# First feed forward of a sandwich block as one run of tile pairs, with the router's exponential taken through tanh

## The chip, the cores and the metric

One core of a Trainium2 chip (trn2). The metric is the device time of one execution in microseconds; the medians are over separate executions, the profile is of one more.

## The reference

Input x is 16 batches of 256 tokens of width 128. Three steps follow each other, each on the layer-normed x:

```
x = x + 0.5 * ffn(layernorm(x))
x = x + attention(layernorm(x))       # 16 heads of 64
x = x + 0.5 * ffn(layernorm(x))

def ffn(x):                            # 64 experts, 128 -> 96 -> 128
    probs = softmax(x @ gate_w.T)
    top_w, top_i = top_k(probs, 8)
    top_w = top_w / sum(top_w)
    out = sum over the 8 experts e of  top_w[e] * (silu(x @ wg[e]) * (x @ wu[e])) @ wd[e]
```

Since the eight weights are divided by their own sum, the softmax needs only exp(logit - largest) at the chosen places, up to a factor that cancels.

## The kernel before

The first feed forward is a block of its own (`first_feed_forward`, L1047 and below), and the change touches nothing else. All data are fp32.

**Routing.** Class `Router` takes one batch (256 tokens, two rows of 128 per partition) through steps spread over the engines. VectorE normalises the tokens into `xr` (`norm`, L92); TensorE transposes them (`turn`, L101) and multiplies by the gate (`logits`, L111); ScalarE copies both out of PSUM (L106, L118); VectorE finds the best eight and a mask (`pick`, L125 to L133); ScalarE takes the exponential (`exp`, L140); TensorE counts places with the mask (`rank`, L147 to L151); VectorE works out the slot of each token in its expert's region (`slots`, L156 to L167) and the weights (`weigh`, L175 to L184). Then GpSimd writes the rows out to DRAM with 16 indirect DMAs (`place`, L195), into the table `placed_group` of the batch's group. `xr` has room for four batches (`XR`), so `norm` of batch r waits until batch r - 4 is placed.

**Groups.** The 16 batches form three groups of 4, 6 and 6. Once a group is counted, `Lists` works out which tile of 128 rows belongs to which expert. The tile lists have 128, 160 and 160 tiles, so the groups have 64, 80 and 80 pairs of tiles, 224 in all: pairs 0 to 63, 64 to 143 and 144 to 223.

**Pairs.** Class `Expert` takes a pair through a pipeline of four stages. TensorE transposes the rows (`turn_x`, L352), multiplies by gate and up (`gate_up`, L368), transposes the product (`turn_h`, L397) and multiplies by down (`down`, L413). ScalarE does four things per pair: L359, the silu at L379, L404 and L421. VectorE makes `h` (L387) with two instructions. At one step of TensorE's loop the stages work on pairs q+3, q+2, q+1 and q. SyncE's queue loads a pair into a ring of ten (`load`, L337) and stores its result (`store`, L345), nine pairs behind the loads (`STORE_BEHIND`). `ys` holds the results of four pairs, so L421 of pair q waits for the store of pair q - 4.

**Order of the work.** Each engine runs a loop written by hand over the three groups. At each group's end the pipeline is run empty, since the loops end at the group's last pair, SyncE issues the last stores, waits for the next list and for all the rows of the next group to be placed, and starts loading:

```
for g, pairs in enumerate(PAIRS_OF):
    sp.wait_ge(lists[g].ready, 1)
    wait_placed(sp, FROM[g + 1])
```

Routing of later batches is woven into the pair loops. The table `ROUTED` maps a pair to the batch whose `norm` starts there; `turn` comes 1 pair later, `logits` 3, `pick` and `exp` 5, `rank` 6, `slots` 7 and `weigh` 8. Batches 0 to 4 are routed before the first pair; batches 5 to 9 start at pairs 0, 10, 20, 30 and 40; batches 10 to 15 at pairs 64, 75, 86, 97, 108 and 119. The next group's list is worked out in six parts over the last 12 pairs of a group (from pairs 52 and 132). VectorE also prepares the gather of each batch's results (`index_y_of`, L1244 to L1257) at three pairs in ten, and in the last group it adds up the gathered rows of six batches every 12 pairs.

Of the kernel before, what the change touches and what calls it, by code (L numbers as in the profile page):

```python
# [8 lines left out]
ALU = mybir.AluOpType  # L9
ACT = mybir.ActivationFunctionType  # L10
# [36 lines left out]
class Router:  # L47


    def __init__(self, nc, sem, tag, ps, shared, index, slot_of, long_rows):  # L50
        self.nc, self.ps, self.index, self.slot_of, self.long_rows = nc, ps, index, slot_of, long_rows
        (self.xs, self.xr, self.stats_s, self.mean_var, self.var_eps, self.rstd_s, self.neg_half, self.xT, self.logits_s, self.best,
         self.neg, self.rest, self.mask, self.exp_s, self.keys, self.sums, self.ident, self.rw, self.strict, self.ones,
         self.dest0) = shared
        def s(name):
            return sem(f"{tag}_{name}")
        self.moments, self.chain, self.var_ready, self.rstd_ready, self.xn_ready = s("moments"), s("chain"), s("var_ready"), s("rstd_ready"), s("xn_ready")
        self.turned, self.xT_ready, self.logits_done, self.logits_taken = s("turned"), s("xT_ready"), s("logits_done"), s("logits_taken")
        self.neg_ready, self.mask_ready, self.exp_done, self.ranked = s("neg_ready"), s("mask_ready"), s("exp_done"), s("ranked")
        self.counted, self.weighed = s("counted"), s("weighed")  # L60
        self.index_ready, self.row_ready = s("index_ready"), s("row_ready")
        self.placed = [s(f"placed{n}_") for n in range(XR)]
# [58 lines left out]
    def pick(self, dve, r):  # L121
# [13 lines left out]
    def exp(self, act, r):  # L135
        act.wait_ge(self.neg_ready, r + 1)
        if r >= 1:
            act.wait_ge(self.weighed, r)
        for s in range(2):
            last = self.nc.scalar.activation(self.exp_s[:, s, :], self.logits_s[:, s, :], ACT.Exp, bias=self.neg[:, s:s + 1])  # L140
        last.then_inc(self.exp_done, 1)
# [29 lines left out]
    def weigh(self, dve, r):  # L171
        nc, at = self.nc, r % XR
        dve.wait_ge(self.exp_done, r + 1)
        weight = self.xr[:, at, :, W_COL:W_COL + E]
        nc.vector.tensor_tensor(weight, self.exp_s[:, :, :], self.mask[:, :, :], ALU.mult).then_inc(self.weighed, 1)  # L175
        dve.wait_ge(self.weighed, r + 1)
# [272 lines left out]
def macaron_block(nc, x, wq, wk, wv, wo, bo, gate_w, expert_w, out):  # L449
# [4 lines left out]
    with ctx:  # L454
# [611 lines left out]
        def first_feed_forward(block):  # L1066
# [12 lines left out]
            LIST_ROOM = 12  # L1079

            def group_of(r):
                return next(g for g in range(len(GROUPS)) if r < FROM[g + 1])

            def routed(g):

                first, stop = (BEFORE if g == 0 else FROM[g + 1]), (FROM[g + 2] if g < LAST else FROM[g + 1])
                count = max(stop - first, 1)
                each = (len(PAIRS_OF[g]) - LIST_ROOM) // count
                return {PAIR_FROM[g] + each * n: first + n for n in range(stop - first)}
# [12 lines left out]
            def _(sp):  # L1102
# [70 lines left out]
            def _(pe):  # L1173
# [10 lines left out]
                pe.wait_ge(experts_in, 16 * 4)  # L1184
                for g, pairs in enumerate(PAIRS_OF):
                    if g >= 1:
                        pe.wait_ge(lists[g].ready, 1)
                    later = lists[g + 1].on_pe(pe) if g < LAST else None
                    for q in range(pairs.start - 3, pairs.stop):
                        expert.on_pe(pe, q, pairs)  # L1190
                        if q - 1 in ROUTED and q - 1 in pairs:
                            router.turn(pe, ROUTED[q - 1])
                        if q - 3 in ROUTED and q - 3 in pairs:
                            router.logits(pe, ROUTED[q - 3])
                        if q - 6 in ROUTED and q - 6 in pairs:
                            router.rank(pe, ROUTED[q - 6])
                        if g < LAST and q in range(LIST_FROM[g] + 1, LIST_FROM[g] + 11, 2):
                            next(later)

            @block.scalar  # L1200
            def _(act):
                act.dma_start(rw[:, :], gate_w).then_inc(rw_in, 16)
                for r in range(BEFORE):
                    router.take_xT(act, r)
                    router.take_logits(act, r)
                    router.exp(act, r)
                for pairs in PAIRS_OF:
                    for q in range(pairs.start - 3, pairs.stop + 1):
                        expert.on_act(act, q, pairs)
                        if q - 2 in ROUTED and q - 2 in pairs:  # L1210
                            router.take_xT(act, ROUTED[q - 2])
                        if q - 4 in ROUTED and q - 4 in pairs:
                            router.take_logits(act, ROUTED[q - 4])
                        if q - 5 in ROUTED and q - 5 in pairs:
                            router.exp(act, ROUTED[q - 5])

            @block.vector
            def _(dve):
# [13 lines left out]
                for _part in lists[0].on_dve(dve, cnt[0], cnt0[0]):  # L1232
                    pass
                router.norm(dve, GROUPS[0], 2)
                router.pick(dve, GROUPS[0])
                router.slots(dve, GROUPS[0], cnt[1])
                router.weigh(dve, GROUPS[0])
                dve.wait_ge(lists[0].ready, 1)
# [19 lines left out]

                for g, pairs in enumerate(PAIRS_OF):
                    if g >= 1:  # L1260
                        dve.wait_ge(lists[g].ready, 1)
                    later = lists[g + 1].on_dve(dve, cnt[g + 1], cnt0[g + 1]) if g < LAST else None
                    for q in range(pairs.start - 2, pairs.stop):
                        expert.on_dve(dve, q, pairs)
                        if q in ROUTED and q in pairs:
                            router.norm(dve, ROUTED[q], 2)
                        if q - 5 in ROUTED and q - 5 in pairs:
                            router.pick(dve, ROUTED[q - 5])
                        if q - 7 in ROUTED and q - 7 in pairs:
                            r = ROUTED[q - 7]  # L1270
                            router.slots(dve, r, cnt[group_of(r)])
                        if q - 8 in ROUTED and q - 8 in pairs:
                            router.weigh(dve, ROUTED[q - 8])
                        j, o = divmod(q - pairs.start, 10)
                        if o == 5 and q in pairs and j < GROUPS[g]:
                            finding = index_y_of(FROM[g] + j, g)
                        if o in (5, 7, 9) and q in pairs and j < GROUPS[g]:
                            next(finding, None)
                        if g < LAST and q in range(LIST_FROM[g], LIST_FROM[g] + 12, 2):
                            next(later, None)  # L1280
                        j, o = divmod(q - pairs.start + 1, FOLD_EVERY)
                        if g == LAST and o == 0 and 1 <= j <= FOLDS_BEFORE:
                            dve.wait_ge(g_in[(j - 1) % 2], 2 * TOP_K * 16 * ((j - 1) // 2 + 1))
                            folding = fold_rows(dve, j - 1, rows_of[:, (j - 1) % 2, :, :, :], folded, 3 * (j - 1), combined)
                        if g == LAST and 1 <= j <= FOLDS_BEFORE and o < 4:
                            next(folding, None)

# [145 lines left out]
```

## Time and profile before

| | us |
|---|---|
| median of 3 runs | 1757.08 |
| lowest, highest | 1756.32, 1758.01 |
| the profiled execution, its own time | 1761.77 |
| span of its profile | 1760.0 |

| engine | busy us | share of the span |
|---|---|---|
| TensorE matmul | 1401.5 | 80% |
| VectorE | 1033.7 | 59% |
| ScalarE | 1046.5 | 59% |
| GpSimd | 1112.5 | 63% |

The first feed forward takes about the first 570 us, attention the middle, and the last feed forward begins near 1240 us. The shares are means over these stages, which have different limits; what counts here is read from the first stage alone. Rows of DMA instructions (DMA_INDIRECT on POOL, SPq rows) show the issue, and the data land later.

### The profile page before, as it was taken

Reading aid. Unit: us, or ns where it says so; the run is one execution under the profiler, and the core shown is the slowest. Engines: PE = TensorE matmul, PEld = TensorE weight load, DVE = VectorE, ACT = ScalarE, POOL = GpSimd, SP = SyncE. Lnnn points to the kernel's source line nnn. Section 1 sums busy time; section 2 is a strip of 40 time slices with the busy share of each in tenths; the row PEclk is TensorE's granted clock in tenths of the full one; section 3 lists DMA queues with packets and bytes.
Section 4 is the critical chain, followed back from the end, with each engine's and each line's share of the span. In section 5 each row is a group of like instructions: output and inputs, shape, how many; then the busy total and the mean of one; then the engine's idle time right before and its main releaser. Section 6 shows DMA issues by size and latency. Waiting matters only on the chain.

```text
span 1760.0 us, 38548 instructions
## 1 busy us (share of the span) xinstructions
PE 1401.5 (80%) x9699; PEld 1131.0 (64%) x9699; DVE 1033.7 (59%) x4280; ACT 1046.5 (59%) x3169; POOL 1112.5 (63%) x1171
## 2 busy tenths in 40 slices
PE   1248989898997999999999999999467777777737
PEld 0137878887886666676666766677256666666635
DVE  4325545553443788888988898888533333333325
ACT  0028857775765777777777777777235544455520
POOL 5766735677770527676767676643657777777750
PEclk9999989998998999999999999999679999899969
DMA  9967867787886602121212121111154444444438
GB/s 376 386 211 224 245 186 217 232 245 200 227 226 178 207 19 64 57 66 59 64 59 66 57 64 59 52 40 40 62 153 136 139 134 137 134 138 139 131 112 358
DMA packets 255858, 259.59 MB, mean 147 GB/s; under 512 B 34080, under 2 KB 230816, under 8 KB 253088
## 3 DMA queue, kind: packets, MB, share of 16 engines
q1 hardware_dynamic: 212496, 166.86, 31.7%
q0 software_dynamic: 43008, 90.25, 15.6%
q8 instruction: 90, 1.47, 0.4%
q14 instruction: 120, 0.98, 0.2%
q10 hardware_dynamic: 144, 0.03, 0.0%
HBM read 126.45 MB, written 130.55 MB: 146 GB/s over the span
## 4 chain that ended last, share of the span: by engine, by line
PE 24%; DVE 16%; issue 10%; POOL 9%; DMA 6%; ACT 2%; SPq 1%; DVEq 0%; POOLq 0%; ACTq 0%
POOL y_rows L1324 7%; PE bank L778 5%; PE bank L766 4%; PE bank L788 4%; DMA y_rows<-ys,e_index 4%; PE bank L799 4%; DVE neg_max L974 4%; DVE prob L984 3%; PE bank L759 2%; DMA parts<-y_rows 2%; PE bank L808 2%; POOL placed_rows L195 2%; PE bank L368 1%; DVE rows_of L574 1%; DVE ctxT L992 1%
## 5 line engine op out<-in xcount | busy, mean ns | idle before, releaser
L1324 POOL DMA_INDIRECT y_rows<-ys,e_index x320 | 310.0, 969 | 112.5 <-issue 77.7
L195 POOL DMA_INDIRECT placed_group<-xr,index x256 | 246.7, 964 | 142.0 <-issue 77.0
L195 POOL DMA_INDIRECT placed_rows<-xr,index x256 | 259.7, 1015 | 117.6 <-issue 73.7
L387 DVE SCALAR_TENSOR_TENSOR z_e_h<-bank,z_xg,z_e_silu 128x96 f32<-128x96 f32 x448 | 121.3, 312 | 248.8 <-ACT z_e_silu L379 233.7
L883 ACT ACTIVATE prob<-bank,neg_max 128x256 f32<-128x256 f32 x512 | 237.0, 472 | 31.0 <-DVE neg_max L974 29.9
L368 PE MATMUL bank<-expert_s,z_e_xT 128*128 x896 | 197.0, 344 | 14.7 <-ACT z_e_xT L359 7.5
L974 DVE TENSOR_REDUCE neg_max<-bank 128x2 f32<-128x512 f32 x256 | 174.4, 682 | 27.1 <-PE bank L778 27.0
L706 POOL DMA_INDIRECT rows_of<-y_group,index_y x160 | 153.8, 962 | 46.9 <-issue 46.0
L984 DVE TENSOR_SCALAR prob<-prob,row_inv 128x256 f32<-128x256 f32 x512 | 168.2, 370 | 9.0
L891 ACT ACTIVATE probT<-bank 128x512 f32<-128x512 f32 x256 | 153.4, 599 | 31.3 <-PE bank L788 16.0
L788 PE MATMUL bank<-ident,prob 128*128 128x128 f32 x1024 | 163.6, 283 | 5.7 <-DVE prob L984 1.4
L1372 DVE SCALAR_TENSOR_TENSOR e_match<-xg,match 128x8 f32<-128x8 f32 x320 | 53.7, 223 | 191.0 <-DMA y_rows<-ys,e_index 182.1
L368 PEld LDWEIGHTS bank<-expert_s,z_e_xT 128*128 128x128 f32 x896 | 146.4, 197 | 28.5 <-issue 27.7
L368 PE MATMUL bank<-expert_s,e_xT 128*128 x640 | 146.4, 355 | 6.2 <-issue 5.8
L788 PEld LDWEIGHTS bank<-ident,prob 128*128 128x128 f32 x1024 | 111.3, 141 | 56.3 <-issue 40.7
L397 PE MATMUL bank<-ident,e_h 128*96 128x128 f32 x320 | 69.1, 300 | 98.1 <-DVE e_h L387 97.9
L778 PE MATMUL bank<-qk 64*128 64x256 f32 x1024 | 145.7, 403 | 0.0
L413 PE MATMUL bank<-expert_s,z_e_hT 96*128 x896 | 140.3, 279 | 3.3 <-ACT z_ys L421 3.3
L799 PE MATMUL bank<-probT,v_s 128*64 128x256 f32 x1024 | 139.6, 394 | 0.0
L413 PEld LDWEIGHTS bank<-expert_s,z_e_hT 96*128 96x128 f32 x896 | 119.7, 194 | 5.6 <-issue 4.5
L352 PE MATMUL bank<-ident,z_xg 128*128 128x128 f32 x448 | 90.9, 285 | 39.3 <-DMA z_xg<-placed_group 28.9
L387 DVE SCALAR_TENSOR_TENSOR e_h<-bank,xg,e_silu 128x96 f32<-128x96 f32 x320 | 82.6, 311 | 64.7 <-ACT e_silu L379 53.7
(238 smaller groups left out, 3214.9 us busy)
## 6 DMA issues: line engine op xcount, KB each, us to landing
z_xg<-placed_group SPq DMA_DIRECT2D x448, 96.0 KB
xg<-placed_rows SPq DMA_DIRECT2D x320, 104.0 KB
y_group<-z_ys SPq DMA_DIRECT2D x224, 128.0 KB
placed_group<-zeros SPq DMA_DIRECT2D x3, 6144.0 KB, 19.8
parts<-y_rows SPq DMA_DIRECT2D x16, 1024.0 KB, 20.6
expert_s<-in_expert_w SPq DMA_DIRECT2D x4, 2560.0 KB
placed_rows<-zeros SPq DMA_DIRECT2D x1, 6656.0 KB
y_rows<-ys,e_index POOLq DMA_INDIRECT x320
```

The source lines that it names most:

```text
L195: self.nc.gpsimd.indirect_dma_start(out=table, out_offset=bass.IndirectOffsetOnAxis(ap=self.index[:, r, s, k:k + 1], axis=0), in_=self.xr[ ...
L368: last = self.nc.tensor.matmul(self.gu_ps[q % 2][:, n * GU:(n + 1) * GU], self.xT[:, q % 2, n * P:(n + 1) * P], flat[:, bass.ds(at[n], GU) ...
L387: last = self.nc.vector.scalar_tensor_tensor(out=self.h_s[:, q % 2, n, :], in0=self.gate_of(q)[:, n, F:GU], scalar=self.xg[:, (2 * q + n) ...
L413: last = self.nc.tensor.matmul(self.y_ps[q % 2][:, n * D:(n + 1) * D], self.hT[0:F, q % 2, n * P:(n + 1) * P], flat[:, bass.ds(at + GU, D) ...
L706: nc.gpsimd.indirect_dma_start(out=rows_of[:, j % 2, s, k, :], out_offset=None, in_=y_group[g], in_offset=bass.IndirectOffsetOnAxis(ap=ind ...
L778: last = nc.tensor.matmul(score_ps(2 * p + hh)[:, qt * SEQ:(qt + 1) * SEQ], qk[r, p, 0, qt * P:(qt + 1) * P], qk[r, p, 1, :], start=True, ...
L788: last = nc.tensor.transpose(turn_ps[:, kt * SEQ + qt * P:kt * SEQ + (qt + 1) * P], prob[:, h % PROB_SLOTS, qt, kt * P:(kt + 1) * P], iden ...
L799: last = nc.tensor.matmul(ctx_ps[r:r + DH, 0:SEQ], v_s[:, kt, h * DH:(h + 1) * DH], probT[:, h % 4, kt, :], start=(kt == 0), stop=(kt == 1))
L883: last = nc.scalar.activation(prob[:, h % PROB_SLOTS, qt, :], score_ps(h)[:, qt * SEQ:(qt + 1) * SEQ], ACT.Exp, bias=neg_max[:, h, qt:qt + ...
L974: nc.vector.tensor_reduce(neg_max[:, h, :], score_ps(h)[:, :].rearrange("p (t k) -> p t k", k=SEQ), AX.X, ALU.max, negate=True).then_inc(m ...
L984: last = nc.vector.tensor_scalar(prob[:, h % PROB_SLOTS, qt, :], prob[:, h % PROB_SLOTS, qt, :], row_inv[:, h, qt:qt + 1], None, ALU.mult)
L1324: nc.gpsimd.indirect_dma_start(out=y_rows, out_offset=bass.IndirectOffsetOnAxis(ap=e_index[:, c // IDX_GROUP % IDX_SLOTS, c % IDX_GROUP:c ...
```

## The change

- The three pair loops of each engine become one loop over 224 pairs. TensorE and VectorE wait for a list two pairs ahead of its first tile, inside the run; the pipeline is not emptied.
- SyncE stores up to seven pairs before the new group, then waits for the list and the placed rows, and catches up on the stores at the second and fourth pair of the group.
- Six batches instead of five are routed before the first pair. `ROUTED` is a fixed table: batches 6 to 15 start at pairs 0, 9, 18, 27, 36, 60, 70, 82, 94 and 106. The lists start at pairs 45 and 115 instead of 52 and 132.
- In this block the router's exponential is exp(y) = (1 + tanh(y/2)) / (1 - tanh(y/2)): ScalarE takes Tanh where it took Exp, and `weigh` on VectorE forms the quotient. The last feed forward's router (`long_rows`) keeps Exp.

```diff
-        nc.vector.tensor_scalar(self.neg[:, :], self.best[:, :, 0], -1.0, None, ALU.mult).then_inc(self.neg_ready, 1)
+        nc.vector.tensor_scalar(self.neg[:, :], self.best[:, :, 0], -1.0 if self.long_rows else -0.5, None, ALU.mult).then_inc(self.neg_ready, 1)
...
+                last = self.nc.scalar.activation(self.exp_s[:, s, :], self.logits_s[:, s, :], ACT.Tanh, bias=self.neg[:, s:s + 1], scale=0.5)
...
+            half_tanh, below = self.exp_s, self.rest
+            nc.vector.tensor_scalar(below[:, :, :], half_tanh[:, :, :], -1.0, 1.0, ALU.mult, ALU.add).then_inc(self.ratio, 1)
+            nc.vector.scalar_tensor_tensor(out=weight, in0=half_tanh[:, :, :], scalar=1.0, in1=self.mask[:, :, :], op0=ALU.add, op1=ALU.mult)
+            dve.wait_ge(self.ratio, 2 * r + 1)
+            nc.vector.reciprocal(below[:, :, :], below[:, :, :]).then_inc(self.ratio, 1)
+            dve.wait_ge(self.ratio, 2 * r + 2)
+            nc.vector.tensor_tensor(weight, weight, below[:, :, :], ALU.mult).then_inc(self.weighed, 1)
...
-            BEFORE = GROUPS[0] + 1
+            BEFORE = GROUPS[0] + 2
...
-            ROUTED = {q: r for g in range(len(GROUPS)) for q, r in routed(g).items()}
-            LIST_FROM = [PAIR_FROM[g + 1] - LIST_ROOM for g in range(LAST)]
+            ROUTED = dict(zip((0, 9, 18, 27, 36, 60, 70, 82, 94, 106), range(BEFORE, BATCH)))
+            LIST_FROM = (45, 115)
+            ALL_PAIRS = range(PAIR_FROM[-1])
+            HEAD_START, CAUGHT_UP = 7, 2 * (STORE_BEHIND - 7)
...
+                stored = 0
                 for g, pairs in enumerate(PAIRS_OF):
+                    while g and stored <= pairs.start - HEAD_START:
+                        expert.store(sp, stored, PAIR_FROM[g - 1], y_group[g - 1])
+                        stored += 1
                     sp.wait_ge(lists[g].ready, 1)
                     wait_placed(sp, FROM[g + 1])
                     for q in pairs:
                         expert.load(sp, q, placed_group[g], SHORT_ROW)
-                        if q - STORE_BEHIND in pairs:
-                            expert.store(sp, q - STORE_BEHIND, pairs.start, y_group[g])
-                    for q in pairs[-STORE_BEHIND:]:
-                        expert.store(sp, q, pairs.start, y_group[g])
+                        if stored <= q - STORE_BEHIND or (g and q - pairs.start < CAUGHT_UP and (q - pairs.start) % 2):
+                            of = g if stored >= pairs.start else g - 1
+                            expert.store(sp, stored, PAIR_FROM[of], y_group[of])
+                            stored += 1
...
+                later = [a_list.on_pe(pe) for a_list in lists[1:]]
+                for q in range(-3, ALL_PAIRS.stop):
+                    if q + 2 in PAIR_FROM[1:-1]:
+                        pe.wait_ge(lists[PAIR_FROM.index(q + 2)].ready, 1)
+                    expert.on_pe(pe, q, ALL_PAIRS)
```

**ScalarE, the first batch routed inside the pair loop.** `r_exp` is the router's exponential, `z_e_silu` the pair's silu. Before:

```order
L421 ACTIVATE z_ys<-bank 128x256
L140 ACT_TABLE_LOAD
L140 ACTIVATE r_exp<-r_logits,r_neg 128x64 x2
L359 ACTIVATE z_e_xT<-bank 128x256
L379 ACT_TABLE_LOAD
L379 ACTIVATE z_e_silu<-bank 128x192
```

Now (its line numbers are those of the changed file):

```order
L437 ACTIVATE z_ys<-bank 128x256
L147 ACTIVATE r_exp<-r_logits,r_neg 128x64 x2
L375 ACTIVATE z_e_xT<-bank 128x256
L395 ACTIVATE z_e_silu<-bank 128x192
L420 ACTIVATE z_e_hT<-bank 96x256
```

Both table loads are gone here, and at each later batch of the block; one load stands ahead of the first silu.

**SyncE's queue at the end of the first group.** `z_xg` are loads, `y_group` stores, and `z_list_1` is the second group's list. Before:

```order
L337 DMA z_xg<-placed_group 128x192
L345 DMA y_group<-z_ys 128x2x128 x10
L325 TENSOR_LOAD z_list_1
L337 ISA
L337 DMA z_xg<-placed_group 128x192
```

Now:

```order
L353 DMA z_xg<-placed_group 128x192
L361 DMA y_group<-z_ys 128x2x128 x4
L341 TENSOR_LOAD z_list_1
L353 ISA
L353 DMA z_xg<-placed_group 128x192
```

Six stores of the old group that stood ahead of the first load of the new one now come behind it.

**VectorE, the weights of a batch.** `z_e_h` is the pair's product. Before:

```order
L387 SCALAR_TENSOR_TENSOR z_e_h<-bank,z_xg,z_e_silu 128x96
L175 TENSOR_TENSOR xr<-r_exp,r_mask 128x2x64
L177 TENSOR_REDUCE r_sums<-xr 128x2
L179 TENSOR_SCALAR r_sums<-r_sums 128x2
```

Now:

```order
L403 SCALAR_TENSOR_TENSOR z_e_h<-bank,z_xg,z_e_silu 128x96
L186 TENSOR_SCALAR r_rest<-r_exp 128x128
L187 SCALAR_TENSOR_TENSOR xr<-r_exp,r_mask 128x2x64
L189 RECIPROCAL r_rest<-r_rest 128x128
L191 TENSOR_TENSOR xr<-xr,r_rest 128x2x64
L193 TENSOR_REDUCE r_sums<-xr 128x2
L195 TENSOR_SCALAR r_sums<-r_sums 128x2
```

Three instructions over 128 columns are added between one pair's product and the next, L186, L187 and the RECIPROCAL at L189.

## Rows read from the trace of the kernel before

**Rows 1.** Windows; columns: stretch, length, each engine's busy us, clock, DMA share, GB/s

```profile
117.00:241.00 124.00, 111.82 (x821) 101.40 (x820) 65.47 (x292) 95.88 (x283) 85.14 (x89) 1.00 0.79 231
241.00:250.00 9.00, 3.57 (x13) 2.53 (x14) 1.42 (x7) 1.15 (x3) 0.00 (x0) 0.66 0.54 153
...
417.00:558.00 141.00, 130.37 (x940) 120.39 (x939) 64.51 (x224) 97.81 (x312) 82.82 (x86) 0.98 0.80 217
...
268.00:271.00 3.00, 3.00 (x13) 2.87 (x13) 1.88 (x9) 1.17 (x4) 0.00 (x0) 0.50 0.54 153
540.00:560.00 20.00, 17.91 (x133) 16.37 (x131) 8.26 (x26) 13.79 (x46) 0.00 (x0) 1.00 0.60 169
```

**Rows 2.** Timeline, batches 2 to 9; start, us, engine, line, operation, names, [idle before <-releaser]

```profile
64.18 0.42 DVE L184 TENSOR_SCALAR xr<-xr,r_sums 128x64 f32<-128x64 f32 x2
...
106.39 0.96 POOL L195 DMA_INDIRECT placed_group<-xr,index  x1 [0.30 <-issue]
...
126.64 0.96 POOL L195 DMA_INDIRECT placed_group<-xr,index  x1 [0.30 <-issue]
139.83 0.96 POOL L195 DMA_INDIRECT placed_group<-xr,index  x1 [12.23 <-DVE xr L184]
...
239.83 1.07 POOL L195 DMA_INDIRECT placed_group<-xr,index  x1 [0.30 <-issue]
```

**Rows 3.** Timeline: first transpose of group 1, then the change from group 1 to group 2

```profile
112.63 0.66 PE L352 MATMUL bank<-ident,z_xg 128*128 128x128 f32 x2 [24.34 <-DMA z_xg<-placed_group]
...
242.28 0.24 DVE L290 CAST z_list<-z_l_left 128x160 int32<-128x160 f32 x1
243.81 2.97 SPq L337 DMA_DIRECT2D z_xg<-placed_group  x6
...
246.42 0.45 PE L352 MATMUL bank<-ident,z_xg 128*128 128x128 f32 x1 [4.83 <-issue]
```

**Rows 4.** Timeline, the change from group 2 to group 3

```profile
408.97 0.25 DVE L290 CAST z_list<-z_l_left 128x160 int32<-128x160 f32 x1
...
410.20 2.97 SPq L337 DMA_DIRECT2D z_xg<-placed_group  x6
```

**Rows 5.** ScalarE's silu in four stretches: count, ns min/median/max, first and last start

```profile
L379 ACT ACTIVATE z_e_silu<-bank x77: 330/330/348, 255.6 to 404.5; 128x192 f32<-128x192 f32 x77
...
L379 ACT ACTIVATE z_e_silu<-bank x5: 330/330/331, 404.5 to 422.9; 128x192 f32<-128x192 f32 x5
...
L379 ACT ACTIVATE z_e_silu<-bank x7: 330/330/348, 148.6 to 161.5; 128x192 f32<-128x192 f32 x7
...
L379 ACT ACTIVATE z_e_silu<-bank x4: 330/330/330, 431.0 to 435.6; 128x192 f32<-128x192 f32 x4
```

**Rows 6.** Groups of ScalarE, 117 to 560 us: count, busy, mean ns, idle before

```profile
L140 ACT ACT_TABLE_LOAD x11 | 14.1, 1283 | 0.2
```

**Rows 7.** Timeline of ScalarE around one batch's exponential

```profile
149.45 1.28 ACT L140 ACT_TABLE_LOAD   x1
...
151.62 1.28 ACT L379 ACT_TABLE_LOAD   x1
...
152.91 0.33 ACT L379 ACTIVATE z_e_silu<-bank 128x192 f32<-128x192 f32 x1
```

**Rows 8.** Timeline around the weights of the same batch

```profile
159.04 0.54 DVE L387 SCALAR_TENSOR_TENSOR z_e_h<-bank,z_xg,z_e_silu 128x96 f32<-128x96 f32 x2
...
159.63 0.17 PEld L397 LDWEIGHTS bank<-ident,z_e_h 128*96 128x96 f32 x2 [0.25 <-DVE z_e_h L387]
```

**Rows 9.** Three VectorE lines: count, ns least/median/most

```profile
L133 DVE TENSOR_SCALAR r_mask<-r_rest x32: 226/227/730, 13.0 to 1258.1; 128x128 bf16<-128x128 f32 x32
...
L979 DVE TENSOR_SCALAR row_inv<-row_sum x256: 149/158/690, 581.3 to 1241.4; 128x2 f32<-128x2 f32 x128
...
L981 DVE RECIPROCAL row_inv<-row_inv x256: 165/166/168, 581.5 to 1241.5; 128x2 f32<-128x2 f32 x128
```

**Rows 10.** Waits for DMA from 422 to 556 us: us in total, times, longest

```profile
ACT z_ys L421 <- DMA y_group<-z_ys: 11.5, 18, 1.5
```

More of the change, by code:

```diff
@@ L60, in __init__ @@
         self.counted, self.weighed = s("counted"), s("weighed")
+        self.ratio = None if long_rows else s("ratio")
         self.index_ready, self.row_ready = s("index_ready"), s("row_ready")
@@ L139, in exp @@
         for s in range(2):
-            last = self.nc.scalar.activation(self.exp_s[:, s, :], self.logits_s[:, s, :], ACT.Exp, bias=self.neg[:, s:s + 1])
+            if self.long_rows:
+                last = self.nc.scalar.activation(self.exp_s[:, s, :], self.logits_s[:, s, :], ACT.Exp, bias=self.neg[:, s:s + 1])
+            else:
+                last = self.nc.scalar.activation(self.exp_s[:, s, :], self.logits_s[:, s, :], ACT.Tanh, bias=self.neg[:, s:s + 1], scale=0.5)
         last.then_inc(self.exp_done, 1)
@@ L1120, in _ @@
                         expert.load(sp, q, placed_group[g], SHORT_ROW)
-                        if q - STORE_BEHIND in pairs:
-                            expert.store(sp, q - STORE_BEHIND, pairs.start, y_group[g])
-                    for q in pairs[-STORE_BEHIND:]:
-                        expert.store(sp, q, pairs.start, y_group[g])
+                        if stored <= q - STORE_BEHIND or (g and q - pairs.start < CAUGHT_UP and (q - pairs.start) % 2):
+                            of = g if stored >= pairs.start else g - 1
+                            expert.store(sp, stored, PAIR_FROM[of], y_group[of])
+                            stored += 1
+                for q in range(stored, ALL_PAIRS.stop):
+                    expert.store(sp, q, PAIR_FROM[LAST], y_group[LAST])
                 for n, count in enumerate(sent_by(PAIR_FROM[-1])):
@@ L1184, in _ @@
                 pe.wait_ge(experts_in, 16 * 4)
[L1185 to L1198, printed above, removed]
+                later = [a_list.on_pe(pe) for a_list in lists[1:]]
[3 more added lines that the diff above has]
+                    expert.on_pe(pe, q, ALL_PAIRS)
+                    if q - 1 in ROUTED:
+                        router.turn(pe, ROUTED[q - 1])
+                    if q - 3 in ROUTED:
+                        router.logits(pe, ROUTED[q - 3])
+                    if q - 6 in ROUTED:
+                        router.rank(pe, ROUTED[q - 6])
+                    for n in range(LAST):
+                        if q in range(LIST_FROM[n] + 1, LIST_FROM[n] + 11, 2):
+                            next(later[n])
             @block.scalar
@@ L1206, in _ @@
                     router.exp(act, r)
[L1207 to L1215, printed above, removed]
+                for q in range(-3, ALL_PAIRS.stop + 1):
+                    expert.on_act(act, q, ALL_PAIRS)
+                    if q - 2 in ROUTED:
+                        router.take_xT(act, ROUTED[q - 2])
+                    if q - 4 in ROUTED:
+                        router.take_logits(act, ROUTED[q - 4])
+                    if q - 5 in ROUTED:
+                        router.exp(act, ROUTED[q - 5])
             @block.vector
@@ L1233, in _ @@
                     pass
[L1234 to L1237, printed above, removed]
+                for r in range(GROUPS[0], BEFORE):
+                    router.norm(dve, r, 2)
+                    router.pick(dve, r)
+                    router.slots(dve, r, cnt[1])
+                    router.weigh(dve, r)
                 dve.wait_ge(lists[0].ready, 1)
@@ L1257, in index_y_of @@
                     nc.vector.tensor_copy(index_y[:, j, :, :], y_best[:, :, :]).then_inc(y_index_ready, 1)
[L1259 to L1286, printed above, removed]
@@ new lines, in _ @@
+                later = [lists[n].on_dve(dve, cnt[n], cnt0[n]) for n in range(1, len(GROUPS))]
+                for q in range(-2, ALL_PAIRS.stop):
+                    if q + 2 in PAIR_FROM[1:-1]:
+                        dve.wait_ge(lists[PAIR_FROM.index(q + 2)].ready, 1)
+                    expert.on_dve(dve, q, ALL_PAIRS)
+                    if q in ROUTED:
+                        router.norm(dve, ROUTED[q], 2)
+                    if q - 5 in ROUTED:
+                        router.pick(dve, ROUTED[q - 5])
+                    if q - 7 in ROUTED:
+                        r = ROUTED[q - 7]
+                        router.slots(dve, r, cnt[group_of(r)])
+                    if q - 8 in ROUTED:
+                        router.weigh(dve, ROUTED[q - 8])
+                    for n in range(LAST):
+                        if q in range(LIST_FROM[n], LIST_FROM[n] + 12, 2):
+                            next(later[n], None)
+                    if q < 0:
+                        continue
+                    g = next(g for g, pairs in enumerate(PAIRS_OF) if q in pairs)
+                    j, o = divmod(q - PAIR_FROM[g], 10)
+                    if o == 5 and j < GROUPS[g]:
+                        finding = index_y_of(FROM[g] + j, g)
+                    if o in (5, 7, 9) and j < GROUPS[g]:
+                        next(finding, None)
+                    j, o = divmod(q - PAIR_FROM[g] + 1, FOLD_EVERY)
+                    if g == LAST and o == 0 and 1 <= j <= FOLDS_BEFORE:
+                        dve.wait_ge(g_in[(j - 1) % 2], 2 * TOP_K * 16 * ((j - 1) // 2 + 1))
+                        folding = fold_rows(dve, j - 1, rows_of[:, (j - 1) % 2, :, :, :], folded, 3 * (j - 1), combined)
+                    if g == LAST and 1 <= j <= FOLDS_BEFORE and o < 4:
+                        next(folding, None)
```

10 lines of the change are left out of this document (3 added, 7 removed).

## The prediction, made before the change was run

> **What bounds the kernel now.** The changed block is the first third of the span, so I read windows of it first. In a stretch with pairs, TensorE's matmuls are busy 111.8 of 124 us and again 130.4 of 141 us; ScalarE 95.9 of 124 [rows 1]. Four undisturbed silus start 4.6 us apart from first to last, 1.54 us a pair [rows 5]: TensorE sets that pace, with ScalarE close behind, and VectorE has about half of it free. GpSimd's placements and the stores lie beside it until something waits for them.
>
> Then the two changes of group. At the first, TensorE is busy 3.6 of 9 us and the granted clock averages 0.66 [rows 1]. The last list value is made at 242.5, the first load leaves at 243.81, the first transpose starts at 246.42 [rows 3]. GpSimd issued the group's last placement at 239.83 [rows 2]. So list and placed rows come nearly together there, and taking away one alone gives little. At the second change the list ends at 409.2 and the load leaves at 410.20 [rows 4]; the placements of that group are earlier, so only the run-out and the list's late start hold it.
>
> Who holds GpSimd? Its placements stand 1.266 us apart (139.83 to 239.83, 79 steps), but it idled 12.23 us before batch 5 for that batch's weights [rows 2]. That gap is what routing one more batch ahead fills.
>
> Last, each batch routed among the pairs. ScalarE loads a table at 149.45 and one at 151.62, 1.28 us each; the silu that follows waits until 152.91 [rows 7]. Seven silus around it take 12.9 us, six steps, where 1.54 each would be 9.2 [rows 5]. There are 11 such batches, with 22 loads [rows 6] (the loads of the other line have the same count).
>
> **Term 1, the first change of group.** Batch 5 is now ready when batch 4's last placement is issued at 126.64. Batches 5 to 9 follow without a gap (6 is ready near 141 us, when GpSimd wants it near 148; each later one is earlier still against its turn), so the last placement is at 126.64 + 80 x 1.266 = 227.9. From last placement to first transpose the trace has 6.2 us (106.39 to 112.63) and 6.6 (239.83 to 246.42) [rows 2, 3]; with 6.4 the second group's first transpose is at 234.3, 12.1 us earlier than now. The pairs would reach it near 225.5, since they also lose five batches' table loads: they stand some 9 us. So the first group's table loads and everything saved before pair 64 are worth nothing in themselves; GpSimd is next. Six stores go behind the loads, and ScalarE would feel it only at pair 62's copy of y, which itself comes after the wait. The clock falls in that wait as it does now. From first transpose to pair 67's silu the trace has 9.2 us, 246.42 to 255.6 [rows 3, 5]. There three pairs were already done at the restart; after the change they are still in the pipeline, at the low clock, and I add 2.2 us for them (less than the 4.6 of three pairs, since their first stages are done). Pair 67's silu then starts at 234.3 + 11.4 = 245.7. **Gain 9.9 us.**
>
> **Term 2, the body of the second group**, silus 67 to 143, now 148.9 us [rows 5].
> - Six batches' table loads go. Of the 3.7 us excess above, ranking, weights and the other router work would stay; 1.8 is the low end, 2.9 the high end, and I take 2.1: gain 12.6.
> - Three times after such a stall the clock was at 0.50 for 3.4 us, as from 268 to 271 us [rows 1]. Half of 3.4 is the most that costs; I take 1.0 each: gain 3.0.
> - One batch fewer is turned and multiplied here (10 has moved ahead, half of 11's work too): gain 1.5, bounded by 0 and the excess of about 2 that a batch has without tables.
> - Five weighings fall here, each with three more VectorE instructions: L133 is an instruction over 128 columns, 0.23 us [rows 9], and two of the three should cost 0.23 to 0.31. Of a 128-column reciprocal there is no row. From below it costs as L133, 0.23; from above, 165 against 149 ns for two columns [rows 9] is 8 ns a column, or 1.2 us. I take 1.0, near the upper end, since that is the only row of this operation. So 1.5 us more per batch. What waits behind it is the next pair's product: it already starts at 159.04, 0.5 late, and TensorE waits 0.25 for it [rows 8]. The free time is used up, so nearly all lies on the path: loss 7.5 (ends 4 and 9).
> - The second list's last part, some ten dependent VectorE steps in 3.1 us, fell in the run-out; now it stands between two products: loss 2.5 with the rest of the list.
>
> Sum: 12.6 + 3.0 + 1.5 - 7.5 - 2.5 = **gain 7.1 us.**
>
> Two rules of the Trainium skill speak to this term. Rows first: the two loads are 1283 ns each and the idle before 11 of them is 0.2 us in all [rows 6]. The page "ScalarE: Activation LUTs", section "What ACT_TABLE_LOAD costs", adds a drain of about 1.38 us to each load; by it a batch would give back 5.3 us (estimate), and the time would be near 1711. And on the reciprocal, for which only two columns are shown [rows 9]: "VectorE: DVE Perf Modes", section "First, the fixed hardware budget", says it is an iterative divide with a repeat count of 8; taken as eight cycles a column it speaks against this change, with about 1.1 us (estimate) for 128 columns, and the sum would move by 0.5 us.
>
> **Term 3, the second change of group.** Silus 143 to 147 now take 18.4 us [rows 5]. GpSimd finishes batch 15 near 355 us, and pair 144's load is wanted near 375, so placement no longer holds it. Four pairs at 1.54 and a register load of 0.4 make 6.6. The load, however, waits on SyncE for the store of pair 137, whose result is copied just behind the silu of pair 140, while TensorE wants pair 144 just ahead of the silu of 143: three pairs, 4.6 us, less about 1.1 at either end, leave 2.4. It takes 1.0 to 1.3 us from list to issue and 2.6 to landing [rows 3, 4], with the store ahead of it. That is a stand of 2.0 us (ends 0 and 5). 18.4 - 8.6 = **gain 9.8 us.**
>
> **What stays.** Routing batch 5 ahead costs nothing: TensorE stood 24.34 us before its first transpose [rows 3]. Batches 0 to 3 are weighed 1.5 us slower; GpSimd's queue covers them. Its narrowest margin is batch 2, whose weights end at 64.6 [rows 2], while its placements begin at 106.39 - 31 x 1.266 = 67.1. The third group and all after it are untouched and only start earlier. GpSimd's gathers begin about 50 us earlier against the folds.
>
> **Sum.** 9.9 + 7.1 + 9.8 = 26.8 us. The profiled execution took 1761.8, so it would take 1735.0; the median of the runs is 4.7 lower, 1757.1 - 26.8 = 1730.3, which I give as **1730**.
>
> **Rivals.**
> - *Data set the pace (slower).* DMA share is 0.79 to 0.80 with pairs and placements or gathers, and 0.60 with pairs alone [rows 1]. If the denser run makes loads or stores late, each pair pays. ScalarE already waits 11.5 us for stores in the third group [rows 10]. The point is 0.17 us on each of the 160 pairs behind the first group: that eats 26.8. At 0.25 us the time is 1730 + 40 = 1770, or 1757 + 13. Against it: 13 pairs instead of 11.5 in 20 us bring the share to about 0.9, and the longest of those waits is 1.5 us. Chance 0.04.
> - *The second change does not close.* Pair 144's load lands 5 us late and the clock falls to 1.2 GHz as it does now, another 4 us: 1730 + 7 = 1737, with a dear weighing on top 1741. For it: loads wait behind stores that wait for the pipeline itself. Chance 0.19.
> - *The tables were worth more.* At the whole excess, 3.7 us a batch, six give 9.6 more: 1720. For it: ScalarE is nearly as full as TensorE [rows 1], so what it loses it hardly regains. Against: the 3.7 holds router work that stays. By the drain of the page named above it would be this way and further. Chance 0.15.
> - *The change doesn't feed GpSimd:* batch 5 or 6 comes late, the 12 us idle stays, and the heavier weighing is paid: 26.8 - 12.1 - 10 leaves 1752 to 1757. Chance 0.02 for a result within the noise.
> - The forecast itself: 0.60.
>
> **Numbers.** The fast end adds tables at 2.9 (4.8 us), weighing at its low end (3.5) and no stand at 144 (2.0): about 1720, and the third rival reaches there, so 1719. The slow end adds weighing 1.5, tables 1.8, the second rival's 7 and some of the first: 1743. Differences below 0.2% (3.5 us) can't be told from none here. Faster 0.94, same 0.02, slower 0.04.
>
> **What would show it.** Right: two table loads in the block; placements without a gap from 107 to about 249 us, batch 9's last near 228; the second group's first transpose near 234 after a stand of about 9 us; silu gaps of 4.35 us gone; a RECIPROCAL near 1.0 us on 128 columns and TensorE waiting for the product after it; silus 67 to 143 in about 142 us; 2 us of idle at pair 144. Wrong: a gap in the placements, a stand at 144 with a clock of 0.50, waits for loads or stores in all windows, or an attention stage of another length.

## The result, and the profile after

The changed kernel takes 1745.38 us (median of 5 runs, 1742.96 to 1746.18), the kernel before 1756.48 beside it. The ratio is 0.9933, 95% interval 0.9918 to 0.9948: by it 11.8 us faster, where 26.8 were forecast, and outside the stated range. Run again later beside the kernel before, it gave 0.9952 (0.9938 to 0.9966).

The profiled execution took 1744.61 us, span 1742.9. Between the two profiles lie 17.1 us of span; the profile of before happened to be 5 us above its own median, this one at it. So places are read from the profiles, and what an edit is worth from the ratios.

First, a window of the changed kernel in the first group (columns as in [rows 1]):

```profile
118.00:232.00 114.00, 102.08 (x744) 92.37 (x743) 66.41 (x290) 74.96 (x246) 86.65 (x90) 0.99 0.81 238
```

ScalarE has come down from 77% to 66% of the first group, VectorE has gone up from 53% to 58%, and TensorE stays at 90%, as in [rows 1]. Nothing was won there. ScalarE's silu, first and last start (before in [rows 5] for pairs 67 and later):

```profile
L395 ACT ACTIVATE z_e_silu<-bank x63: 316/331/333, 117.5 to 241.5; 128x192 f32<-128x192 f32 x63
...
L395 ACT ACTIVATE z_e_silu<-bank x76: 317/331/332, 252.4 to 395.8; 128x192 f32<-128x192 f32 x76
```

Silus 0 to 62, the whole first group, take 124.0 us. The same of the kernel before:

```profile
L379 ACT ACTIVATE z_e_silu<-bank x63: 330/330/348, 116.9 to 237.1; 128x192 f32<-128x192 f32 x63
```

So 120.1 us have become 124.0, although ten of its table loads are gone. GpSimd did what was forecast. Its timeline, against [rows 2]: batch 4's last placement, batch 5's first, batch 9's last:

```profile
127.07 0.96 POOL L211 DMA_INDIRECT placed_group<-xr,index  x1 [0.30 <-issue]
128.33 0.96 POOL L211 DMA_INDIRECT placed_group<-xr,index  x1 [0.30 <-issue]
...
228.66 0.96 POOL L211 DMA_INDIRECT placed_group<-xr,index  x1 [0.30 <-issue]
```

The idle of 12.23 us is gone and batch 9 is placed 11.2 us earlier. But nobody waits for it: the timeline of the first change of group, beside [rows 3], shows another holder.

```profile
235.17 0.24 DVE L306 CAST z_list<-z_l_left 128x160 int32<-128x160 f32 x1
...
240.85 2.72 SPq L353 DMA_DIRECT2D z_xg<-placed_group  x4
...
244.22 0.44 PE L368 MATMUL bank<-ident,z_xg 128*128 128x128 f32 x2 [2.14 <-DMA z_xg<-placed_group]
```

The rows are placed near 232 (where nothing else holds it, in e3, e5, e7 and e10, the load leaves 3.3 to 4.0 us after the last placement) and the list is done at 235.4. The load still leaves only at 240.85, behind the store of pair 57, and TensorE stands: it waits 2.14 us for the new group's first rows. Where the first group's time went shows at one batch's weights (timeline, beside [rows 8]):

```profile
139.16 0.42 DVE L200 TENSOR_SCALAR xr<-xr,r_sums 128x64 f32<-128x64 f32 x2
...
139.49 0.54 DVE L403 SCALAR_TENSOR_TENSOR z_e_h<-bank,z_xg,z_e_silu 128x96 f32<-128x96 f32 x2
...
140.08 0.17 PEld L413 LDWEIGHTS bank<-ident,z_e_h 128*96 128x96 f32 x2 [1.09 <-DVE z_e_h L403]
```

The weights run without a gap from 136.80 to 139.58 on VectorE, and TensorE's weight load idles 1.09 us for the product behind them, where it idled 0.25 before. The new reciprocal over 128 columns, by its line (count, ns least/median/most):

```profile
L189 DVE RECIPROCAL r_rest<-r_rest x16: 944/945/952, 15.4 to 347.0; 128x128 f32<-128x128 f32 x16
```

All profiles in one table, us between starts of silus (worked out from every silu of each trace). The rest of the span, from silu 223 to the end, is 1199.8 to 1202.6 in all of them, before included.

| kernel | start of silu 0 | 0 to 62 | 62 to 67, first change | 67 to 142 | 142 to 147, second change | 147 to 223 |
|---|---|---|---|---|---|---|
| before | 116.9 | 120.1 | 18.5 | 147.6 | 19.7 | 135.0 |
| changed | 117.5 | 124.0 | 11.0 | 143.3 | 10.6 | 136.1 |
| changed, again | 118.0 | 124.8 | 11.1 | 142.9 | 11.2 | 135.1 |
| e1 Exp back | 116.9 | 125.1 | 11.0 | 149.7 | 10.7 | 137.2 |
| e2 tanh alone | 117.6 | 116.8 | 20.6 | 145.0 | 18.9 | 136.0 |
| e3 no quotient | 117.3 | 116.0 | 11.3 | 142.3 | 10.6 | 135.1 |
| e4 head start 9 | 117.2 | 124.7 | 8.6 | 142.8 | 8.0 | 138.3 |
| e9 index moved | 117.1 | 121.4 | 8.5 | 142.6 | 8.4 | 136.4 |
| e10 quotient moved | 117.5 | 118.1 | 9.5 | 141.2 | 9.2 | 134.6 |
| e6 six results | 117.2 | 125.3 | 8.6 | 143.7 | 8.0 | 138.1 |
| e7 no quotient, 9 | 116.6 | 117.9 | 10.9 | 140.3 | 8.4 | 136.3 |
| e8 list in parts | 117.7 | 120.6 | 10.2 | 142.8 | 9.1 | 138.4 |
| e5 both, lists too | 117.6 | 114.4 | 13.1 | 141.0 | 11.6 | 134.0 |
| e12 groups 4, 5, 7 | 117.0 | 113.1 | 9.8 | 142.5 | 9.2 | 135.1 |

The two profiles of the changed kernel differ by up to 1.0 us in a stretch, so a difference of 1 us in this table proves nothing.

### The profile page after: what moved, and what is told of

Its sections match the earlier page's. It is cut to its first block, busy times and chain, and to the rows that moved or that the text cites. A ratio compares the mean times of both kernels' runs of the same rounds, so it can differ in the third digit from the quotient of the medians.

```text
span 1742.9 us, 38575 instructions
## 1 busy us (share of the span) xinstructions
PE 1396.4 (80%) x9699; PEld 1126.6 (65%) x9699; DVE 1054.4 (60%) x4328; ACT 1021.1 (59%) x3147; POOL 1112.4 (64%) x1171
## 4 chain that ended last, share of the span: by engine, by line
PE 24%; DVE 16%; issue 10%; POOL 9%; DMA 6%; ACT 2%; SPq 1%; DVEq 0%; POOLq 0%; ACTq 0%
POOL y_rows L1343 7%; PE bank L794 5%; PE bank L782 4%; DMA y_rows<-ys,e_index 4%; PE bank L804 4%; PE bank L815 4%; DVE neg_max L990 4%; DVE prob L1000 3%; PE bank L775 2%; DMA parts<-y_rows 2%; POOL placed_rows L211 2%; PE bank L824 2%; PE bank L384 1%; DVE rows_of L590 1%; DVE ctxT L1008 1%
## 5 line engine op out<-in xcount | busy, mean ns | idle before, releaser
L211 POOL DMA_INDIRECT placed_rows<-xr,index x256 | 259.8, 1015 | 117.6 <-issue 73.9
L384 PE MATMUL bank<-expert_s,z_e_xT 128*128 x896 | 191.3, 337 | 11.6 <-DVE z_e_h L403 4.9
L722 POOL DMA_INDIRECT rows_of<-y_group,index_y x160 | 153.7, 961 | 46.9 <-issue 46.0
L384 PEld LDWEIGHTS bank<-expert_s,z_e_xT 128*128 128x128 f32 x896 | 142.5, 193 | 23.4 <-issue 23.0
L384 PE MATMUL bank<-expert_s,e_xT 128*128 x640 | 148.9, 360 | 6.6 <-issue 5.6
L1184 POOL DMA_INDIRECT rows_of<-y_group,index_y x96 | 92.6, 964 | 53.9 <-issue 27.7
L384 PEld LDWEIGHTS bank<-expert_s,e_xT 128*128 128x128 f32 x640 | 113.3, 211 | 13.9 <-issue 13.8
```

The costliest lines, as they stand in the source:

```text
L211: self.nc.gpsimd.indirect_dma_start(out=table, out_offset=bass.IndirectOffsetOnAxis(ap=self.index[:, r, s, k:k + 1], axis=0), in_=self.xr[ ...
L384: last = self.nc.tensor.matmul(self.gu_ps[q % 2][:, n * GU:(n + 1) * GU], self.xT[:, q % 2, n * P:(n + 1) * P], flat[:, bass.ds(at[n], GU) ...
L722: nc.gpsimd.indirect_dma_start(out=rows_of[:, j % 2, s, k, :], out_offset=None, in_=y_group[g], in_offset=bass.IndirectOffsetOnAxis(ap=ind ...
```

## The experiments

Each was compared with the kernel before on its own chip, whose medians were 1755.5 to 1757.3; 0.001 of the ratio is 1.76 us.

**e1: the single run alone.** Exp as before, no quotient.

```diff
-                last = self.nc.scalar.activation(self.exp_s[:, s, :], self.logits_s[:, s, :], ACT.Tanh, bias=self.neg[:, s:s + 1], scale=0.5)
+            last = self.nc.scalar.activation(self.exp_s[:, s, :], self.logits_s[:, s, :], ACT.Exp, bias=self.neg[:, s:s + 1])
```

> The changed kernel (1745) with Exp in place of tanh and its quotient, one run of pairs kept. Theory A (VectorE took the place of ScalarE: the quotient costs the pairs about as much as the table loads did, and the gain is the single run): 1745 to 1751, table loads back and silu gaps of 4.3 us with them. Theory B (the tables give the gain, as the forecast had it, and the single run gives almost nothing): 1753 to 1758.

1750.31, ratio 0.9963 (0.9950 to 0.9975).

**e2: tanh alone**, in the kernel before, with the same quotient.

```diff
+                last = self.nc.scalar.activation(self.exp_s[:, s, :], self.logits_s[:, s, :], ACT.Tanh, bias=self.neg[:, s:s + 1], scale=0.5)
```

> The kernel before (1756.5) with tanh and the quotient, everything else as before. Theory A: 1751 to 1758, since what ScalarE gives back VectorE takes, and GpSimd's idle of 12 us before batch 5 stays. Theory B: 1740 to 1747, as six batches of the second group give back 2 us each.

1753.86, ratio 0.9987 (0.9975 to 1.0000). Alone the two parts give 6.5 and 2.3 us, 8.8 together, where the change gave 11.8 and 8.4 in its two comparisons: they about add up. Theory B falls in both: the tables are not the gain. The table of stretches says where they go in e2: the first group is done 2.6 us earlier and stands longer (first change 20.6 instead of 18.5), since GpSimd's last placement is issued at 240.5, later than in the kernel before (239.8). Theory A is half right in e1: gaps of 4.35 us are back ten times, and the second group takes 6.4 us more, but the first only 1.1. Part of the 6.4 can be the clock: from 250 to 400 us e1 has 13.6 us at a granted clock of 0.50, the changed kernel 3.4.

**e3: the quotient left out.**

```diff
-            nc.vector.tensor_scalar(below[:, :, :], half_tanh[:, :, :], -1.0, 1.0, ALU.mult, ALU.add).then_inc(self.ratio, 1)
-            nc.vector.reciprocal(below[:, :, :], below[:, :, :]).then_inc(self.ratio, 1)
-            nc.vector.tensor_tensor(weight, weight, below[:, :, :], ALU.mult).then_inc(self.weighed, 1)
```

> The changed kernel with the weights left as (1 + tanh) times the mask: the instruction for 1 - tanh, the reciprocal and the product are left out, so the weights are not the reference's. Theory A: 1727 to 1735, ten batches by 1.5 to 2 us less what the first change of group holds back. Theory B (VectorE's extra 1.5 us is mostly hidden): 1740 to 1745.

1737.40, ratio 0.9895 (0.9878 to 0.9913): between the two theories. The silus of the first group in e1 and in e3:

```profile
L382 ACT ACTIVATE z_e_silu<-bank x63: 330/330/348, 116.9 to 242.1; 128x192 f32<-128x192 f32 x63
...
L389 ACT ACTIVATE z_e_silu<-bank x63: 316/330/331, 117.3 to 233.3; 128x192 f32<-128x192 f32 x63
```

In the first group the quotient costs 8.0 us (124.0 less 116.0), 1.6 for each of five weighings, as forecast for the second. In the second it costs 1.1 for five. The gaps at pairs 83 and 95 are 1.82 us there instead of 3.15; but new gaps of 2.5 to 3.0 us come at pairs 87, 101, 108, 112 and 131. At the first four an engine waits for a late load or store; at 131 the clock falls to 0.50. The waits from 246 to 400 us (waiter <- awaited: us in total, times, longest):

```profile
ACT z_ys L431 <- DMA y_group<-z_ys: 6.8, 10, 1.3
PEld bank L362 <- DMA z_xg<-placed_group: 4.8, 5, 1.5
```

In the changed kernel these are 0.3 and 1.8. So late stores and loads take part of what VectorE gives back.

**e4: the head start.** Stores stop 9 pairs ahead of a new group.

```diff
-            HEAD_START, CAUGHT_UP = 7, 2 * (STORE_BEHIND - 7)
+            HEAD_START, CAUGHT_UP = 9, 2 * (STORE_BEHIND - 9)
```

> The changed kernel with the stores stopped 9 pairs ahead of a new group instead of 7, so that its first load leaves two pairs earlier. Theory A: the stands of 2.1 and 1.6 us at pairs 64 and 144 go, 1741 to 1743. Theory C (the loads that come late at the two changes are what ate the forecast gain): 1737 or less.

1740.51, ratio 0.9900 (0.9883 to 0.9918). Both stands go: 2.4 and 2.6 us less at the two changes. In the profile the third group gives 2.2 back. The median lies just under theory A's range, 3.5 us above theory C's: the stands were real and are not the main loss. Against the changed kernel's 0.9933 this is 5.8 us, where its profile is 1.9 us shorter; how much of that is the difference of chips is not settled.

**e8: the list's end in three parts**, on e4.

```diff
+        yield
...
-                        if q in range(LIST_FROM[n], LIST_FROM[n] + 12, 2):
+                        if q - LIST_FROM[n] in (0, 2, 4, 6, 8, 10, 11, 12):
```

> The kernel of e4 (1740.5), with the last part of each list, ten dependent VectorE instructions at one pair, cut into three parts at three pairs. Theory A (VectorE holds the pairs wherever its work is bunched): the gaps of 3.9 us at pair 60 and 3.8 us at pair 130 shrink, 1736 to 1738.5. Theory B (the list's end is not on the path once stores and loads are early): 1740 to 1741.5.

1742.81, ratio 0.9926 (0.9910 to 0.9941): not faster, if anything slower. The gaps at pairs 60 and 130 (3.9 and 3.8 us) are gone from its profile and silus 0 to 62 take 120.6, but the first change takes 10.2 us instead of 8.6, and the time gains nothing. Theory A fails here: unbunching one place was not enough. The trace shows one reason: with its end spread over three pairs the list is done at 235.2, as late as in e4 (235.8), though the pairs come earlier.

**e5: VectorE's work spread.** Same instructions as e8, other pairs.

```diff
+                    if q - 6 in ROUTED:
+                        router.divide(dve, ROUTED[q - 6])
...
-                    if o == 5 and j < GROUPS[g]:
+                    if o == 1 and j < GROUPS[g]:
...
-            ROUTED = dict(zip((0, 9, 18, 27, 36, 60, 70, 82, 94, 106), range(BEFORE, BATCH)))
-            LIST_FROM = (45, 115)
+            ROUTED = dict(zip((0, 9, 18, 27, 36, 60, 70, 80, 90, 100), range(BEFORE, BATCH)))
+            LIST_FROM = (46, 112)
```

> The kernel of e8 with the quotient moved from the pair of the weights to a pair of its own (between pick and slots), the index of the gathers at other pairs than pick, and batches 13 to 15 and the second list a few pairs earlier or later so that the list no longer stands right behind the weights. Same work. Theory A: ten batches give back 0.5 to 1 us each, 1728 to 1733. Theory D (behind VectorE stand late loads and stores, which take what VectorE gives back): within 2 us of e8, with waits for loads and stores in the second group.

1735.38, ratio 0.9882 (0.9866 to 0.9897). It lies between the two theories: 7.7 us under e8 by the ratios, 0.8 for each of ten batches as theory A has it, but not down to A's 1733. It is as fast as the kernels without a quotient, with all of the work done. The first group is down to 114.4 us, and now the stand appears that the forecast had: GpSimd's last placement of batch 9, then load and transpose (timeline):

```profile
228.97 0.96 POOL L218 DMA_INDIRECT placed_group<-xr,index  x1 [0.30 <-issue]
```

```profile
232.56 1.94 SPq L362 DMA_DIRECT2D z_xg<-placed_group  x4
...
235.52 0.68 PE L377 MATMUL bank<-ident,z_xg 128*128 128x128 f32 x2 [2.87 <-DMA z_xg<-placed_group]
```

6.55 us from placement to transpose, against the 6.2 and 6.6 of the forecast, and pair 67's silu starts at 245.1, against its 245.7. That close is partly luck: the last placement is 1.1 us later than forecast, and the steps behind the transpose take 9.6 us for its 11.4.

**e6: six results in flight** instead of four, on e4.

```diff
-        self.sent = [s(f"sent{n}_") for n in range(YP)]
+        self.sent = [s(f"sent{n}_") for n in range(yp)]
...
+Z_YP = 6
```

> The kernel of e4 with room for the results of six pairs instead of four in the first feed forward, so that ScalarE waits less for stores. Theory A: within 1.5 us of e4 (1739 to 1742), stores are late only where nothing else holds the pairs. Theory D: 2 to 5 us faster than e4.

1741.48, ratio 0.9914 (0.9898 to 0.9930): no gain, as theory A has it. In e4's arrangement late stores are not what holds the pairs.

**e7: quotient left out and head start 9**, the edits of e3 and e4 together.

```diff
-            nc.vector.reciprocal(below[:, :, :], below[:, :, :]).then_inc(self.ratio, 1)
...
+            HEAD_START, CAUGHT_UP = 9, 2 * (STORE_BEHIND - 9)
```

> The kernel of e3 (quotient left out, so the weights are not the reference's) with the stores stopped 9 pairs ahead of a group as in e4. Theory A (the two losses add up): 5 to 6 us faster than e3, 1731 to 1733, and 8 to 10 faster than e4. Theory D: 1734 or more, with loads and stores waited for in the second group.

1734.22, ratio 0.9884 (0.9867 to 0.9901): by the ratios 2.8 us under e4 and 1.9 under e3, less than the sum, as theory D has it. Its profile says otherwise: it is 10.8 us shorter than the changed kernel's, where e3's and e4's are 7.8 and 1.9 shorter. So whether the losses add up is not settled. It waits 6.9 us for stores, 12 times, from 118 to 400 us; but at the first change both e3 and e7 stand behind GpSimd, whose last placement is issued at 228.6 and 228.8, and pair 67's silu starts at 244.6 and 245.4, so earlier stores could win nothing there.

**e9 and e10: the two moves of e5, each alone**, on e4: the index of the gathers, and the quotient.

```diff
-                    if o in (5, 7, 9) and j < GROUPS[g]:
+                    if o in (1, 2, 3) and j < GROUPS[g]:
```

> The kernel of e4 with one edit: the index of the gathers, which VectorE works out at pairs 5, 7 and 9 of each ten, moves to pairs 1, 2 and 3 of each ten, away from pick, slots and weights. Theory A (bunched VectorE work holds the first group, each bunch for itself): silus 0 to 62 take 118 to 121 us instead of 124.7. Theory E (only the quotient's length counts, since leaving it out gave 116.0): 124 to 125.

```diff
+                    if q - 6 in ROUTED:
+                        router.divide(dve, ROUTED[q - 6])
```

> The kernel of e4 with one edit: the three instructions of the quotient move from the pair of the weights to the pair between pick and slots. Theory A: silus 0 to 62 take 118 to 121 us, and with e9 the two make up the 114.4 of e5. Theory E: 116 to 117, all that leaving the quotient out gave.

e9: 1738.21, ratio 0.9905 (0.9887 to 0.9923), silus 0 to 62 in 121.4, just above theory A's range. e10: 1735.07, ratio 0.9887 (0.9868 to 0.9906), 118.1, in it. Against e4's 124.7 the moves give 3.3 and 6.5 us in the first group. Their sum is 9.8 and e5 has 10.3, but e5 holds the list in parts as well, which alone gave 4.1 (e8); so the three gains overlap. Theory E falls in both. The quotient's length is unchanged in e10; what counted was that it stood in one piece with the weights. Left out on the same base (e7), it gives 117.9, hardly better than moved. The changed kernel's ratio beside e9 on the same chip is 0.9952 (below), against which e9 is 8.3 us faster, so e9's ratio is no sign that its 3.3 us were lost. The waits of TensorE's weight load for `h`, and of ScalarE for stores, 118 to 545 us, in the changed kernel and in e10:

```profile
PEld bank L413 <- DVE z_e_h L403: 30.4, 33, 2.3
ACT z_ys L437 <- DMA y_group<-z_ys: 12.7, 21, 1.6
```

```profile
PEld bank L420 <- DVE z_e_h L410: 18.5, 28, 2.6
ACT z_ys L444 <- DMA y_group<-z_ys: 16.5, 35, 1.5
```

**e12: groups of 4, 5 and 7**, on e5, so that the second group needs batches 4 to 8 alone.

```diff
-GROUPS = (4, 6, 6)
-FROM = (0, 4, 10, 16)
+GROUPS = (4, 5, 7)
+FROM = (0, 4, 9, 16)
...
+            ROUTED = dict(zip((0, 9, 18, 27, 51, 62, 72, 82, 92, 102), range(BEFORE, BATCH)))
+            LIST_FROM = (37, 112)
```

> The kernel of e5 with groups of 4, 5 and 7 batches instead of 4, 6 and 6, and batches 9 to 15 and the lists at pairs that fit. In e5 the pairs come to the second group before GpSimd has placed its sixth batch and stand 5.5 us. If GpSimd's placements are the next limit, that stand goes, since the second group now needs one batch (20 us) less, and the time is 3 to 5 us under e5, some 0.9855 of the kernel before. If late loads and stores are the next limit, it stays at e5's 0.988.

1731.95, ratio 0.9867 (0.9848 to 0.9887), the fastest of all, 2.6 us under e5 by the ratios, short of the 3 to 5 expected. Its interval overlaps e5's and the chips differ, so that last step is not shown; that it beats both the kernel before and the changed one is clear. The gap of 5.5 us at pair 63 is gone, and the first change is down to 9.8 us from 13.1. Its waits (118 to 545 us) show what may stand next:

```profile
ACT z_ys L446 <- DMA y_group<-z_ys: 26.2, 37, 1.6
PEld bank L377 <- DMA z_xg<-placed_group: 9.7, 16, 1.2
PE bank L393 <- DVE z_e_h L412: 7.9, 18, 0.9
PEld bank L422 <- DVE z_e_h L412: 7.4, 21, 0.8
```

The weight load's wait for `h` has fallen from 30.4 to 7.4 us, ScalarE's for stores has risen from 12.7 to 26.2. That late stores are the next limit is not tested: e6's larger ring was run on e4 alone.

**The changed kernel again.**

> The changed kernel once more, on the chip of the last comparisons, to have its ratio beside theirs: 0.9933 within 0.0015, and silus 0 to 62 in 124 us.

1746.33, ratio 0.9952 (0.9938 to 0.9966), silus 0 to 62 in 124.8 us. The ratio is 0.0019 off the first one, more than the 0.0015 expected, so differences of two thousandths between kernels measured on different chips prove nothing.

## Why the prediction was wrong

- **Term 1, the step that failed:** "The pairs would reach it near 225.5, since they also lose five batches' table loads: they stand some 9 us. So the first group's table loads and everything saved before pair 64 are worth nothing in themselves." The loads were subtracted, but what the same change adds to the first group was not. TensorE was ready for pair 64 at 242.1 (244.22 less the 2.14 it stood), 16.6 us later. Gain 3.2 us (255.6 to 252.4) instead of 9.9.
- **What the runs show in its place.** Silus 0 to 62, from the kernel before to the changed one in three steps: the single run alone (e1) adds 5.0 us, tanh without the quotient (e1 to e3) takes 9.1 off, the quotient adds 8.0. So the tables gave back 1.8 a batch, near the 2.1 taken, and the other 13.0 stood in term 1 at nothing; the quotient was priced in term 2, for its own five weighings alone. Of e1's 5.0, the list's end is some 2.3 (a gap of 3.9 us at pair 60 where 1.54 would do), and e1 has two falls of the granted clock to 0.50 for 3.4 us there, where the kernel before has none: at most half of 6.8 (estimate). The rest is open, and so is how the steps would divide in another order.
- **The mechanism behind it was right, and its condition was not met.** Once VectorE's work is out of the way, GpSimd does hold the first change: in e3, e5, e7 and e10 silu 62 starts anywhere from 232.0 to 235.7, and pair 67's silu at 244.6 to 245.4 in all four, where the forecast had 245.7. With a batch less to wait for (e12) it starts at 239.9.
- **Term 2.** By its own ends, silus 67 to 143, 148.9 us became 146.7: gain 2.2 where 7.1 were forecast. (In the table, which ends a silu earlier and so leaves out the stand at pair 144, it is 4.2.) At the pair, the prices were near. The pair with the exponential and the next took 4.35 + 1.02 us and take 2.27 + 1.19, 1.9 us less each time, against the 2.1 taken. Pairs 83 and 95, with a weighing each, take 1.54 in e1 and 3.15 in the changed kernel, so 1.6 more, against the 1.5 taken; the reciprocal in it takes 0.945 us, against 1.0. What was mis-sized is the single run: 3.0 + 1.5 - 2.5 was a gain of 2.0, and e1's silus 67 to 142 take 2.1 longer than the kernel before's. The second list's parts at pairs 120 and 130 take 3.0 and 5.0 us in the changed kernel, 4.9 over two ordinary pairs where 2.5 were taken, and of the three falls of the clock one is left, near 373 us.
- **The pages named in term 2.** By the Trainium skill, page "ScalarE: Activation LUTs", section "What ACT_TABLE_LOAD costs", a batch would have given back 5.3 us (estimate); the 1.9 us measured speak against it. By the Trainium skill, page "VectorE: DVE Perf Modes", section "First, the fixed hardware budget", the reciprocal has a repeat count of 8; taken as eight cycles a column that is 1.1 us (estimate), and the measured 0.945 is nearer to it than to L133's 0.23.
- **Term 3** held: by its own ends, silus 143 to 147 went from 18.4 to 7.2, a gain of 11.2 against 9.8, and the stand, which falls just ahead of silu 143, was 1.6 us for the 2.0 forecast. So did the cause, the load behind the store: e4 removes it.
- **What stays.** The third group took 1.1 us more and the tail 1.7 less, together 0.6 less.
- By the profiles the gain is 17.1 us, so places explain 9.7 of the missing 15. The other 5 are the sum's base: the profiled execution of before was above its median by as much, and I took the gain to carry over in full. In which stretch these 5 us lie is not known.
- **The rivals.** Data as the limit did not make it slower, but waits for loads and stores grow once VectorE's work is out of the way (e3, e7, e12). The second change closed. The tables were not worth more. GpSimd was fed. The rival that came true, VectorE's added work in the first group, I had not listed.

Still open: why the third group takes 138 us in e4, e6 and e8 and 134 to 137 in the others, and what the rest of e1's 5.0 us is.

## What to carry to other kernels

Price what a change adds in every stretch in which it occurs, not only in the one that is being summed: before a saving is called worth nothing because something else is next, add up what the same change costs ahead of it. Where an engine is half idle on average but its extra work comes in pieces longer than one period's slack, the pieces' places matter as much as their length: on the same base (e4), moving three instructions to a free pair gave 6.5 us in the first group, and leaving the quotient out gave 6.8.

## What the hardware showed that I had not expected

- VectorE's reciprocal takes 945 ns over 128 columns and 165 over two, so 6.2 ns a column, while a TENSOR_SCALAR over 128 columns takes 0.22 us.
- Tanh and silu run from one table: after the load at 116.0, ahead of the first silu, ten batches' tanh stand among 224 silus without another.
- The granted clock fell to 0.50 for 3.4 us among the pairs in most kernels, and not always at the same place: near 158 and 373 us in the changed one, near 196 and 374 when it ran again. With the first fall the gap at pair 22 was 5.54 us, without it 3.37.
